# Counting the rows of odd node tiles on ScalarE, and moving the last-row steps into the first layer

**Profiler page.** One profiled execution on the slowest core, in us unless ns is written; L12 is line 12 of the kernel. 1 busy time (PEld: TensorE's weight loads), 2 busy tenths in 40 slices (PEclk: granted clock), 3 DMA queues, 4 the chain that ended last, 5 costly groups with the idle time before them and its releaser, 6 DMA issues.

```text
span 3652.8 us, 79229 instructions
## 1 busy us (share of the span) xinstructions
PE 3125.6 (86%) x22125; PEld 2257.7 (62%) x22287; DVE 2233.2 (61%) x6414; ACT 1319.6 (36%) x3403; POOL 2528.7 (69%) x2661
## 2 busy tenths in 40 slices
PE   3399999997489999976899999998999999999983
PEld 1188888886488899965455555555555555555543
DVE  5688888885500000018677777777777777777767
ACT  5366666664200000004333333333333333333330
POOL 4566666664577777764777777777777777777765
PEclk9999999998699999988999999999999999999995
DMA  7355455555255555542455555555555555555552
GB/s 205 106 175 165 167 176 175 174 175 188 71 183 195 201 206 193 210 151 64 128 146 145 147 145 144 147 145 144 147 145 147 146 147 145 146 149 144 146 137 71
DMA packets 291048, 560.67 MB, mean 153 GB/s; under 512 B 65717, under 2 KB 178610, under 8 KB 282978
## 3 DMA queue, kind: packets, MB, share of 16 engines
q1 hardware_dynamic: 204082, 376.46, 31.2%
q0 software_dynamic: 86832, 182.82, 20.2%
HBM read 344.93 MB, written 214.10 MB: 153 GB/s over the span
## 4 chain that ended last, share of the span: by engine, by line
PE 63%; issue 10%; DMA 8%; DVE 7%; POOL 7%; ACT 3%; DVEq 1%; ACTq 0%; SPq 0%; POOLq 0%
PE bank_d L1143 23%; PE bank_a L1030 12%; PE bank_a L1005 9%; POOL got L720 6%; DMA got<-table,idx_win 6%; PE bank_d L1018 6%; PE bank_c L1052 4%; PE bank_b L1111 3%; PE bank_a L1119 2%; ACT got L880 2%; PE bank_c L1119 2%; DVE region L1485 1%; DMA region<-dst_rows,head_idx 1%; POOL got L710 1%; PE bank_b L1044 1%
## 5 line engine op out<-in xcount | busy, mean ns | idle before, releaser
L720 POOL DMA_INDIRECT got<-table,idx_win x1452 | 1376.6, 948 | 483.2 <-issue 367.1
L1143 PE MATMUL bank_d<-region 128*128 128x512 bf16 x5718 | 1337.9, 384 | 8.8 <-issue 0.4
L720 POOL DMA_INDIRECT got<-table,idx_turn x992 | 945.3, 953 | 459.4 <-issue 311.1
L1143 PEld LDWEIGHTS bank_d<-region 128*128 128x128 bf16 x5880 | 582.7, 99 | 632.3 <-issue 26.0
L1542 DVE TENSOR_SCALAR region<-bank_d 128x512 bf16<-128x512 bf16 x1960 | 705.2, 415 | 53.6 <-PE bank_d L1143 35.2
L880 ACT ACTIVATE got<-got,wgt_t 128x128 f32<-128x128 f32 x1452 | 463.8, 390 | 313.8 <-DMA got<-table,idx_win 312.5
L874 ACT COPY rows<-bank_b 128x512 f32<-128x512 f32 x403 | 236.2, 586 | 823.6 <-PE bank_b L1111 816.2
L1553 DVE TENSOR_TENSOR_SCAN scan<-mask,scan,bank_a 128x512 f32<-128x512 bf16 x241 | 308.4, 1279 | 191.2 <-PE bank_a L1119 191.0
L1485 DVE TENSOR_SCALAR region<-bank_d,cell_t 128x294 bf16<-128x294 bf16 x1116 | 404.5, 362 | 0.0
L1052 PE MATMUL bank_c<-region 128*128 128x294 bf16 x1116 | 326.7, 293 | 55.3 <-DVE region L1485 52.0
L1444 DVE TENSOR_TENSOR_SCAN scan<-region,scan,bank_d 128x96 f32<-128x96 bf16 x60 | 24.8, 414 | 551.2 <-PE bank_d L1018 549.1
(11 more groups left out here) (186 smaller groups left out, 3185.2 us busy)
## 6 DMA issues: line engine op xcount, KB each, us to landing
scan_rows<-rows SPq DMA_DIRECT2D x403, 256.0 KB
mask<-max_mask SPq DMA_DIRECT2D x363, 128.0 KB
kept_counts<-region SPq DMA_DIRECT2D x16, 2646.0 KB
region<-kept_counts SPq DMA_DIRECT2D x16, 2646.0 KB
kept_counts<-xin SPq DMA_DIRECT2D x15, 2646.0 KB
xin<-kept_counts SPq DMA_DIRECT2D x15, 2646.0 KB
got<-table,idx_win POOLq DMA_INDIRECT x1452
got<-table,idx_turn POOLq DMA_INDIRECT x992
```

Of the source, the lines that this page charges most:

```text
L720: nc.gpsimd.indirect_dma_start(got[:, s, c, :], None, table[k][:, :], bass.IndirectOffsetOnAxis(ap=window[:, c:c + 1], axis=0))\
L1143: a = nc.tensor.matmul(pick_bank, parts[:, n, t, :], hot_src[:, t % HOTS, :], start=(t == 0 and n == 0), stop=(t == TILES - 1 and n == 2))
```

**Timings so far.**

| | before |
|---|---|
| median of 3 runs | 3655.92 us (3654.46 to 3663.14) |
| profiled execution, time | 3654.62 us |
| profiled execution, span | 3652.8 us |
| TensorE busy | 3125.6 us (86%) |
| VectorE busy | 2233.2 us (61%) |
| ScalarE busy | 1319.6 us (36%) |
| GpSimd busy | 2528.7 us (69%) |
| mean granted TensorE clock, share of full speed | 0.946 |

**Computes.**

```python
def gcn_conv(x, src, dst, W, b):
    h = x @ W.T
    src_a, dst_a = concat([src, loop]), concat([dst, loop])
    deg = segment_sum(ones, dst_a)
    dinv = where(deg > 0, rsqrt(deg), 0.0)
    msg = h[src_a] * (dinv[src_a] * dinv[dst_a])[:, None]
    return segment_sum(msg, dst_a) + b

x = layernorm(x + gcn_conv(relu(gcn_conv(x, W1, b1)), W2, b2))
pooled = relu((x[src] * edge_weight[:, None]) @ pool_w.T + pool_b)
aggregate = maximum(segment_max(pooled, dst), 0.0)
x = layernorm(x + relu(concat([x, aggregate]) @ final_w.T + final_b))
```

**Change tried.** ScalarE counts the rows of the 24 odd node tiles with Sign and a sum, between its head counts and between groups of three transposed blocks; VectorE keeps the 25 even tiles. One VectorE operation turns the sums of signs into counts. On VectorE the steps for masks and span go behind the 13 copies of transposed blocks. The 20-odd steps that find each node's last row become `find_last`, called in the second turn of the first layer (on the short way) after the one-hot matrices of chunk 20.

```diff
@@ gpsimd
                 if t >= 4:
-                    pool.wait_ge(level_done, t - 3)
+                    pool.wait_ge((level_done, sign_done)[t % 2], t // 2 - 1)
@@ scalar
-            for t in range(TILES):
-                if t >= 2:
-                    act.wait_ge(counted, t - 1)
-                nc.scalar.activation(sign_junk[:, t % 2, :], bank_d[:, 0, 0:HEADS], ACT.Sign, scale=-1.0,
-                                     bias=idh[:, t:t + 1], accum_out=signs[:, t:t + 1]).then_inc(counted, 1)
-            for n in range(BLOCKS, FLIPPED):
-                act.wait_ge(flipped, n + 1)
-                nc.scalar.copy(flips[n][3], bank_a[:, n % 2, 0:P]).then_inc(flip_kept, 1)
+            def head_signs(n):
+                for t in range(n * TG, (n + 1) * TG):
+                    if t >= 2:
+                        act.wait_ge(counted, t - 1)
+                    nc.scalar.activation(sign_junk[:, t % 2, :], bank_d[:, 0, 0:HEADS], ACT.Sign, scale=-1.0,
+                                         bias=idh[:, t:t + 1], accum_out=signs[:, t:t + 1]).then_inc(counted, 1)
+
+            def level_signs(t):
+                act.wait_ge(level_got[t % 4], 16 * (t // 4 + 1))
+                nc.scalar.copy(h4[:, t, :], level[:, t % 4, 0:GE:P])
+                wait(act, sign_done, t // 2)
+                nc.scalar.activation(level_sign[:, :], level[:, t % 4, :], ACT.Sign, scale=-1.0,
+                                     bias=idh[:, t:t + 1], accum_out=inner[:, t:t + 1]).then_inc(sign_done, 1)
+
+            def keep_flips(n):
+                for n in range(n, min(n + 3, FLIPPED)):
+                    act.wait_ge(flipped, n + 1)
+                    nc.scalar.copy(flips[n][3], bank_a[:, n % 2, 0:P]).then_inc(flip_kept, 1)
+
+            for n in range(TURNS):
+                head_signs(n)
+                if n > 1:
+                    level_signs(4 * n - 7)
+                    level_signs(4 * n - 5)
+            for n in range(BLOCKS, FLIPPED, 3):
+                keep_flips(n)
+                t = 4 * TURNS - 7 + 2 * ((n - BLOCKS) // 3)
+                if t < TILES:
+                    level_signs(t)
@@ vector
-                if t > 0:
-                    dve.wait_ge(level_done, t)
+                wait(dve, level_done, t // 2)
...
-            between = [prepare_offsets, prepare_masks, prepare_max_mask, prepare_span]
+            between = [prepare_offsets]
             between += [lambda n=n: take(n) for n in range(BLOCKS)]
-            between += [prepare_low, prepare_cell, prepare_columns]
+            between += [prepare_masks, prepare_max_mask, prepare_span, prepare_low, prepare_cell, prepare_columns]
...
-                if t >= LAG:
+                if t >= LAG and t % 2 == 0:
                     count_row(t - LAG)
...
-            dve.wait_ge(level_done, TILES)
+            dve.wait_ge(sign_done, TILES // 2)
+            dve.wait_ge(level_done, TILES - TILES // 2)
+            nc.vector.tensor_scalar(inner[:, 1:TILES:2], inner[:, 1:TILES:2], 0.5, GE / 2.0, ALU.mult, ALU.add)\
+               .then_inc(level_done, 1)
+            dve.wait_ge(level_done, TILES - TILES // 2 + 1)
...
-            then(nc.vector.tensor_tensor(le4[:, :, :], h4[:, :, :],
...
+            def find_last():
+                m[0] = 1
+                then(nc.vector.tensor_tensor(le4[:, :, :], h4[:, :, :],
...
+                first_nodes(0)
...
                             nc.vector.tensor_scalar(hot_cell[:, j % 4, 0:CELLS], iota, cell_t[:, bass.ds(c, 1)],
                                                     None, ALU.is_equal).then_inc(hot_ready[k], 1)
+                            if isinstance(i, int) and i == 1 and j == 20:
+                                find_last()
```

More of the change, by code:

```diff
@@ L103, in program @@
         EB = BLOCKS * P
-        words = 9 * EB + 4 * GE + GE + 2 * HEADS + 5 * F
+        words = 9 * EB + 4 * GE + 2 * GE + 2 * HEADS + 5 * F
         second = 3 * TILES * F // 2 + TILES * DC // 2 + 2 * TG * F + 4 * P // 2 + 4 * (CELLS + CELLS % 2) // 2 \
@@ L139, in program @@
         sign_junk = part([P, 2, HEADS])
+        level_sign = part([P, GE])
         wraw = part([P, 5, F])
@@ L280, in program @@
         level_done = sem("level_done")
+        sign_done = sem("sign_done")
         count_done = sem("count_done")
@@ L311, in program @@
         win_ready = sems("win_ready", 3)
-        gathered = [sems(f"gathered{k}_", SLOTS) for k in range(3)]
+        gathered = [sems(f"gathered{k}_", (SLOTS, SLOTS, RING)[k]) for k in range(3)]
         scaled = sem("scaled")
         turned = sems("turned", 3)
-        mask_here = [sems(f"mask_here{k}_", SLOTS) for k in range(3)]
+        mask_here = [sems(f"mask_here{k}_", (SLOTS, SLOTS, RING)[k]) for k in range(3)]
         scanned = sems("scanned", 3)
@@ L318, in program @@
         rows_ready = sems("rows_ready", 3)
-        stored = [sems(f"stored{k}_", SLOTS) for k in range(3)]
+        stored = [sems(f"stored{k}_", (SLOTS, SLOTS, 2)[k]) for k in range(3)]
         hot_ready = sems("hot_ready", 1)
@@ L1367, in _ @@
             then(nc.vector.tensor_copy(short_p[:, :], bank_c[:, 1, P:P + 1]))
-            then(nc.vector.tensor_tensor(le4[:, :, :], h4[:, :, :],
[L1369 to L1395, removed]
+            def find_last():
+                m[0] = 1
+                then(nc.vector.tensor_tensor(le4[:, :, :], h4[:, :, :],
+                                             ids[:, :].rearrange("p (t c) -> p t c", c=1).to_broadcast([P, TILES, GC]),
+                                             ALU.is_le))
+                then(nc.vector.tensor_reduce(nle[:, :], le4[:, :, :], AX.X, ALU.add))
+                then(nc.vector.tensor_tensor(h4[:, :, :], h4[:, :, :], le4[:, :, :], ALU.mult))
+                then(nc.vector.tensor_reduce(first_dst[:, :], h4[:, :, :], AX.X, ALU.max))
+                then(nc.vector.scalar_tensor_tensor(out=pos[:, :], in0=head_row[:, :], scalar=float(GC), in1=nle[:, :],
+                                                    op0=ALU.mult, op1=ALU.add))
+                then(nc.vector.tensor_scalar(pos[:, :], pos[:, :], -1.0, 0.0, ALU.add, ALU.max))
+                then(nc.vector.tensor_tensor(posd[:, :], ids[:, :], first_dst[:, :], ALU.subtract))
+                then(nc.vector.tensor_scalar(posd[:, :], posd[:, :], WIN - 1.0, None, ALU.min))
+                then(nc.vector.scalar_tensor_tensor(out=pos[:, :], in0=pos[:, :], scalar=float(WIN), in1=posd[:, :],
+                                                    op0=ALU.mult, op1=ALU.add))
+                then(nc.vector.tensor_copy(last_i[:, :], last_f[:, :]))
+                nc.vector.tensor_scalar(edge_i[:, :], last_i[:, :], P - 1, None, ALU.bitwise_and)
+                then(nc.vector.tensor_scalar(chunk_i[:, :], last_i[:, :], GE - P, None, ALU.bitwise_and))
+                then(nc.vector.scalar_tensor_tensor(out=last_f[:, :], in0=edge_i[:, :], scalar=GC - 1.0,
+                                                    in1=last_i[:, :], op0=ALU.mult, op1=ALU.add))
+                then(nc.vector.scalar_tensor_tensor(out=last_f[:, :], in0=chunk_i[:, :], scalar=1.0 / P - 1.0,
+                                                    in1=last_f[:, :], op0=ALU.mult, op1=ALU.add))
+                then(nc.vector.tensor_tensor(posd[:, :], pos[:, :], last_f[:, :], ALU.subtract))
+                then(nc.vector.scalar_tensor_tensor(out=posd[:, :], in0=posd[:, :], scalar=short_p[:, 0:1],
+                                                    in1=last_f[:, :], op0=ALU.mult, op1=ALU.add))
+                for w, t in ((0, posd), (1, last_f)):
+                    nc.vector.tensor_copy(last_idx[:, w, 0:TILES], t[:, :])
+                    then(nc.vector.tensor_copy(last_idx[:, w, TILES:TILES + 2 * TG], t[:, 0:2 * TG]))
+                first_nodes(0)
@@ L1396, in _, with first_nodes @@
+            def first_nodes(k):
+                wait(dve, node_win_ready, k * WINDOWS)
+                for h in range(2):
+                    nc.vector.tensor_copy(node_win[:, h, :], last_idx[:, k // 2, h * TG:(h + 1) * TG])\
+                       .then_inc(node_win_ready, 1)
             dve.wait_ge(bias_kept, 1)
@@ L1401, in _ @@
                 op0, op1 = (ALU.mult, ALU.add) if k < 2 else (ALU.add, ALU.max)
[L1404 to L1407, removed]
+                if k > 0:
+                    first_nodes(k)
                 def short():
@@ L1502, in general @@
                 def general():
+                    if k == 0:
+                        find_last()
                     first_windows(k)
```

**Estimate beforehand.** Destination-row gathers were taken to pace the preparation and TensorE the second turn. A gain of 3 us in the preparation and a loss of 3 in the second turn summed to no change: 3656 us, range 3647 to 3663.

**After the run.** Change in run time: +0.48%.

The changed kernel takes 3676.74 us (median of six runs, 3672.06 to 3679.03) against 3658.24 us of the kernel before, run beside it: a ratio of 1.0048, 95% interval 1.0035 to 1.0061. It is 18.5 us slower.

What follows compares the result with a forecast made beforehand.

Steps and rivals of the forecast that it cites:

- GpSimd's gathers, held up by the counts, pace the preparation: Until 110.5 us: destination-row gathers set the pace; GpSimd idles 49.3 us, 26.9 us of it for VectorE's counts to free buffers.
- The counts end near 93 us instead of 105.3: Preparation: gather 20 near 54 us, then 29 more at 1.25 us and 3.25 us of landing, end near 93.
- 28 blocks remain behind the last count, at 0.41 us each, 11.5 us: ScalarE, preparation: 28 of 70 transposed blocks remain after its last count, taking 11.5 us and giving most of the gain back.
- a gain of 12 us: Preparation: the earlier end of the gathers, near 93 instead of 105.3 us, set against 11.5 us of transposed blocks.
- Behind the last block come the bias and degree matmuls: TensorE reaches these matmuls only behind ScalarE's blocks; scaling then starts at 93 + 11.5 + 5.2 = 109.7 against 110.5 us.
- The last-row steps gain nothing by leaving the preparation: Before the first layer: removing these 5.2 us gains nothing, as the first products wait for table gathers landing at 136.26 us.
- In the second turn they cost some 3 us: First layer's second turn: TensorE sets the pace, four one-hot buffers cover about 2 us, so last-row steps lose some 3 us.

**Why the prediction was wrong.**

The forecast was no change, 3656 us; the kernel became 18.5 us slower. Two causes are shown. **The main one, 9.9 of the 15.1 us that the profile places: ScalarE works its list in order, and 28 of its 70 transposed blocks now stand behind its last row count, 11.4 us (103.11 to 114.51 us), with the bias and degree matmuls on TensorE behind them, so the scaling of the table starts at 120.4 us instead of 110.5.** With those blocks moved into ScalarE's idle time and nothing else altered, the scaling started 9.1 us behind the last gather instead of 20.4 (8.4 before the change), and the loss fell from 0.48% to 0.23%. The second cause, the other 5.2 us: the steps for the last rows, moved into the second turn of the first layer, leave TensorE without a matrix; with them alone put back, the third products of that turn, counted from the end of the first turn, came 0.5 us late instead of 5.2. With both undone the ratio was 1.0001 (0.9992 to 1.0010), where the blocks moved alone had left 1.0023 (1.0014 to 1.0032).

Point by point:

- *GpSimd's gathers, held up by the counts, pace the preparation.* Right. Once the counts are shared, by the profile ScalarE's hold it up for 10.7 us and VectorE's for 12.0, where VectorE's alone did for 26.9.
- *The counts end near 93 us instead of 105.3.* This step failed. The gathers ended 2 us earlier: the last was issued at 100.06 us instead of 102.08. The forecast let the 21st gather leave near 54 us and 29 more (28 remain) follow at 1.25 us. The 21st left at 60.13, because the count that frees its buffer stood on VectorE behind the edge steps, which ran until 58.2 us; and the 28 behind it came 1.43 us apart on average. The trace of the kernel before already had both: its 21st gather left at 61.96 us and the rest came 1.43 us apart too, so the change brought this stretch forward by 1.8 us and did not quicken it. In both kernels the 21st to 23rd gather took 5.5 to 7.6 us to land, where those from the 27th on took 3.1 to 3.9, and three stores of masks are issued from 58 us on (from 60 us before); that these stores slow them was not tried. With all counts put back on VectorE the last gather left 1 to 2 us later than with shared ones, one execution of each; no run shows the sharing to be worth more.
- *28 blocks remain behind the last count, at 0.41 us each, 11.5 us.* Right: 11.4 us. The forecast had the cost, but set it against a gain of 12 us that was not there. That sum is the failure: -12 + 11.5 became -3.06 (ScalarE's last gather landed at 102.27 us, the last of all before at 105.33) + 0.84 (the last count) + 11.40 + 0.74 (5.91 us from the last block to the scaling, 5.17 from the last landing before) = 9.92 us.
- *Behind the last block come the bias and degree matmuls.* Right: VectorE waits 11.5 us for the bias matmul. The Trainium skill, "PSUM — Partial Sum Buffer", section "Engine vs sequencer instructions", says that the queues of ScalarE, VectorE and GpSimd are strictly first in, first out; the trace agrees for ScalarE: it idled 4.96 and 7.29 us in front of two row counts whose gathers had not landed, and took up none of the copies behind them, which ran in that same time once they were listed first. TensorE could not go on meanwhile: it stood 22.56 us for ScalarE's next copy.
- *The last-row steps gain nothing by leaving the preparation.* Right: back there they cost nothing that the trace shows.
- *In the second turn they cost some 3 us.* Mis-sized: 5.2 us. The four buffers covered 2.0 us (TensorE works on from 199.09 to 201.09), as forecast. TensorE then idled 3.74 us, since behind the steps the next matrix has to be made first, and in the next 3 us its granted clock was 0.55, most of it the lower of the two levels, 1.2 and 2.4 GHz: by estimate another 1.4 us (3 x 0.45). The forecast had no term for the clock. The Trainium skill, "TensorE: Matmul & The Clock Gate", section "What's actually happening", has the clock fall to 1.2 GHz when TensorE goes idle; the trace agrees, with 1.00 before the gap, 0.55 behind it and 1.00 again from 208 us.
- *The rest.* The profile's two steps make 15.1 us (9.9 + 5.2), where the medians are 18.5 us apart and the two profiled executions 22.0. What is left comes bit by bit (in the profiled pair the lag is 16.4 us behind the first layer and 19.7 behind the second) and is not placed. As much is seen without a cause: with both undone the profiled execution was 0.2 us ahead of the kernel before at the third products of the second turn and 7.2 us behind at its end.

**What to carry to other kernels.**

Work moved to an idle engine takes its place in that engine's order: count what stands behind the moved work's last wait and who needs it, for here ScalarE idled 12 us early and had 11.4 us left over at the end. A gain may be set against such a cost only if it is as sure as the cost: the gathers in the middle were bound by VectorE's edge steps and by transfers that took 5.9 to 7.3 us to land, and not by the counts that were moved; the pace of the same gathers in the kernel before, 1.43 us, was a warning. And steps that fit under a long DMA are free where they are; in a loop that TensorE paces they cost their length less the buffers' cover, plus what the clock takes for the gap.

**What the runs showed of the hardware that was not expected.**

- Two short gaps close together cost TensorE its clock: in the kernel with the last-row steps spread over the second turn, 1.27 and 1.07 us of idling with 0.9 us of work between gave 0.66 of full clock over 10 us. In the changed kernel, gaps of 0.99 and 0.56 us at the same loop edge left it at 1.00, and the one gap of 3.74 us gave 0.55 over the next 3 us.
- VectorE pauses 2.6 to 3.0 us at the edge of the first layer's loop, 29 to 31 us in eleven of them, in every kernel here, with nothing in the profile that it waits for. In the kernel with the last-row steps spread, a second pause of 1.5 to 1.7 us came one chunk later, and the first layer ended some 30 us later than with these steps back in the preparation; what makes either pause was not found.
